# Eight ffn tiles of an attention kernel: transposes moved from TensorE to the DMA engines

**Profiler page.** One profiled execution on the slowest core, in us unless ns is written; L12 is line 12 of the kernel. 1 busy time (PEld: TensorE's weight loads), 2 busy tenths in 40 slices (PEclk: granted clock), 3 DMA queues, 4 the chain that ended last, 5 costly groups with the idle time before them and its releaser, 6 DMA issues.

```text
span 1139.7 us, 19753 instructions
## 1 busy us (share of the span) xinstructions
PE 1130.2 (99%) x6346; PEld 974.8 (86%) x6358; DVE 811.4 (71%) x1753; ACT 769.8 (68%) x2306; POOL 629.2 (55%) x518
## 2 busy tenths in 40 slices
PE   7999999999999999999999999999999999999998
PEld 6888888888888888888888788888888888888886
DVE  7877777777777777688887766656666665656698
ACT  7867677566676766688766566676766677666763
POOL 7854645365544655569656555544655446545433
DMA  8211211111111211224111221110201111020001
GB/s 262 84 34 45 72 43 42 33 48 61 42 43 33 64 36 37 94 79 135 54 58 65 84 67 55 38 47 19 85 2 36 47 38 65 11 70 23 2 6 70
DMA packets 51748, 63.47 MB, mean 56 GB/s; under 512 B 8768, under 2 KB 27584, under 8 KB 51648
## 3 DMA queue, kind: packets, MB, share of 16 engines
q1 hardware_dynamic: 50736, 59.86, 16.8%
q0 software_dynamic: 768, 2.10, 0.6%
q10 hardware_dynamic: 144, 0.26, 0.1%
HBM read 58.01 MB, written 4.19 MB: 55 GB/s over the span
## 4 chain that ended last, share of the span: by engine, by line
PE 99%; DVE 0%; ACT 0%; DMA 0%; issue 0%; DVEq 0%
PE proj L523 15%; PE proj L524 15%; PE proj L525 15%; PE pS L651 9%; PE pO L705 9%; PE pO L706 9%; PE pO L707 9%; PE pV L683 3%; PE pV L684 3%; PE pO L715 3%; PE pT L666 3%; PE proj L537 1%; PE pO L718 1%; PE proj L582 1%; PE proj L576 1%; PE proj L610 0%
## 5 line engine op out<-in xcount | busy, mean ns | idle before, releaser
L889 ACT CAST PS<-pT 64x256 fp32r<-64x256 f32 x256 | 94.1, 367 | 293.9 <-PE pV L684 290.6
L1399 POOL TENSOR_TENSOR t<-t,SIN 128x512 f32<-128x512 f32 x124 | 159.9, 1290 | 185.8 <-ACT t L898 185.2
L523 PE MATMUL proj<-XH,QH 128*128 128x512 f32 x500 | 196.4, 393 | 0.0
L525 PE MATMUL proj<-XH,QL 128*128 128x512 f32 x500 | 194.8, 390 | 0.0
L524 PE MATMUL proj<-XL,QH 128*128 128x512 f32 x500 | 194.6, 389 | 0.0
L705 PE MATMUL pO<-OH,AH 128*128 128x512 f32 x432 | 171.5, 397 | 0.0
L706 PE MATMUL pO<-OL,AH 128*128 128x512 f32 x432 | 169.1, 392 | 0.0
L707 PE MATMUL pO<-OH,AL 128*128 128x512 f32 x432 | 168.4, 390 | 0.0
L1403 POOL TENSOR_TENSOR qT<-qT,t 128x512 f32<-128x512 f32 x124 | 159.9, 1290 | 9.7
L1121 DVE TENSOR_TENSOR qT<-proj,COS 128x512 f32<-128x512 f32 x128 | 88.3, 690 | 94.3 <-PE proj L525 55.6
L976 ACT ACTIVATE pS<-pS,tiny 128x64 f32<-128x64 f32 x504 | 141.2, 280 | 7.2 <-DVE tiny L1304 3.1
(11 more groups left out here) (214 smaller groups left out, 2591.3 us busy)
## 6 DMA issues: line engine op xcount, KB each, us to landing
QR<-wq SPq DMA_DIRECT2D x64, 256.0 KB, 2.7
OR<-wo SPq DMA_DIRECT2D x62, 256.0 KB, 3.1
CR<-ctxT SPq DMA_DIRECT2D x16, 256.0 KB, 5.4
KR<-wk SPq DMA_DIRECT2D x16, 256.0 KB, 2.6
UR<-wv SPq DMA_DIRECT2D x16, 256.0 KB, 3.6
acc<-x SPq DMA_DIRECT2D x15, 256.0 KB, 3.6
out<-acc SPq DMA_DIRECT2D x15, 256.0 KB, 2.0
rawx<-x SPq DMA_DIRECT2D x8, 256.0 KB, 2.8
```

The source lines that it names most:

```text
L523: pe.matmul(dst, lh, rh, start=k == 0, stop=False)
L525: made = pe.matmul(dst, ll, rh, start=False, stop=k == last)
L1399: pool.tensor_tensor(t[:, :], t[:, :], SIN[:, 512 * (s % 2):512 * (s % 2) + 512], ALU.mult).then_inc(g_qs, 1)
```

**Timings so far.**

| | before |
|---|---|
| time, median of 3 runs (lowest to highest) | 1141.97 us (1141.79 to 1142.05) |
| profiled execution: its own time, its span | 1141.51 us, 1139.7 us |
| TensorE busy | 1130.2 us, 99% of the span |
| VectorE, ScalarE, GpSimd busy | 811.4, 769.8, 629.2 us (71%, 68%, 55%) |
| TensorE in the chain that ended last | 99% |
| mean granted TensorE clock | 1.00 of full speed |

**Reference program.**

```python
x = x + _L0_xattn_ref(_layernorm(x, axis=-1), ctx_4096, ctx_4096, pos_BxS2, mask_BxSxS2_ik0, Wq, Wk, Wv, Wo)
x = x + _L0_ffn_ref(_layernorm(x, axis=-1), L0_ffn_kernel, L0_ffn_bias)   # y = inputs @ dequantised(kernel) + bias
```

**Modification.** Tiles 0 to 7 are no longer turned by TensorE. At the end of step n ScalarE and VectorE split the normalised tile as it lies, into the other buffer of `rawx` seen as float16 (512 high and 512 low values in a row), and one transposing DMA transfer of 128 x 1024 float16 (256 KB), issued by SyncE, turns all eight 128 x 128 blocks into `F`. The ffn matmuls wait for that transfer. Tiles 8 to 15 stay as they were.

```diff
@@ bank_uses
-        if n in FFN_AT and not is_last(n):
-            out.append(("f", FFN_AT[n]))
@@
+        def f_split(f):
+            return rawx[:, (f + 1) % 2, :].bitcast(FP16)
@@ sync
+            def turn_split(f):
+                if f:
+                    sp.wait_ge(e_fm, f)
+                else:
+                    sp.wait_ge(e_ct, 16)
+                sp.wait_ge(a_fh, f + 1)
+                sp.wait_ge(v_fl, f + 1)
+                sp.dma_start(F[:, :].rearrange("p (c t) -> p c t", c=8), f_split(f), transpose=True).then_inc(d_ft, 16)
...
+                if n - 1 in FFN_AT and n - 1 < PAIRS:
+                    turn_split(FFN_AT[n - 1])
                 if n - 2 in FFN_AT and n - 2 < PAIRS:
                     store(FFN_AT[n - 2])
@@ tensor
             def ffn_high(f):
                 b = bank(("m", f))
-                pe.wait_ge(a_fh, f + 1)
+                if f < 8:
+                    pe.wait_ge(d_ft, 16 * f + 16)
+                else:
+                    pe.wait_ge(a_fh, f + 1)
...
             def ffn_low(f):
-                pe.wait_ge(v_fl, f + 1)
+                if f >= 8:
+                    pe.wait_ge(v_fl, f + 1)
...
-                if n in FFN_AT and FFN_AT[n] != 8:
+                if is_last(n) and FFN_AT[n] != 8:
                     turn_f(FFN_AT[n])
@@ scalar
+            def f_split_high(f):
+                if f:
+                    act.wait_ge(v_fl, f)
+                else:
+                    act.wait_ge(e_xt, 16)
+                act.wait_ge(v_fn, f + 1)
+                act.copy(f_split(f)[:, 0:512], rawx[:, f % 2, :]).then_inc(a_fh, 1)
...
-                if n - 1 in FFN_AT and FFN_AT[n - 1] != 8:
+                if is_last(n - 1) and FFN_AT[n - 1] != 8:
                     f_high(FFN_AT[n - 1])
...
                     out_high(m - 2)
+                if n in FFN_AT and not is_last(n):
+                    f_split_high(FFN_AT[n])
@@ vector, normalise
-                if i % 8 == 0:
+                if i == 0:
                     dve.wait_ge(e_xt, 16)
-                if i > 1:
-                    dve.wait_ge(e_ft, i - 1)
+                elif i <= 8:
+                    dve.wait_ge(d_ft, 16 * i)
+                elif i > 9:
+                    dve.wait_ge(e_ft, i - 9)
@@ vector
+            def f_split_low(f):
+                dve.wait_ge(a_fh, f + 1)
+                dve.tensor_tensor(f_split(f)[:, 512:1024], rawx[:, f % 2, :], f_split(f)[:, 0:512],
+                                  ALU.subtract).then_inc(v_fl, 1)
...
-                if n - 1 in FFN_AT and FFN_AT[n - 1] != 8:
+                if is_last(n - 1) and FFN_AT[n - 1] != 8:
                     f_low(FFN_AT[n - 1])
...
+                if n in FFN_AT and not is_last(n):
+                    f_split_low(FFN_AT[n])
                 if n - 1 in FFN_AT and not is_last(n - 1):
                     ffn_add(FFN_AT[n - 1])
```

More of the change, by code:

```diff
@@ L242, in build @@
         d_rawx, d_rawm = [sem("d_rawx0"), sem("d_rawx1")], sem("d_rawm")
+        d_ft = sem("d_ft")
         d_cs = [sem(f"d_cs{j}") for j in range(8)]
@@ L838, in x_normalise @@
                 act.activation(x_norm(T), x_source(T), ACT.Identity, bias=x_shift(T), scale=rs).then_inc(a_xn, 1)
+            def f_split_high(f):
[5 more added lines that the diff above has]
+                act.copy(f_split(f)[:, 0:512], rawx[:, f % 2, :]).then_inc(a_fh, 1)
             def f_high(f):
[L841 to L844, removed]
+                act.wait_ge(e_ft, f - 7)
+                if f == 9:
                     act.wait_ge(e_qp, PAIRS)
```

**Outcome.** Run time stayed within half a per cent, down by 0.32%.

| | before | after |
|---|---|---|
| time, median of 8 runs each (lowest to highest) | 1141.78 us (1141.38 to 1142.05) | 1138.18 us (1137.61 to 1138.36) |
| profiled execution: its own time, its span | 1141.51 us, 1139.7 us | 1138.36 us, 1136.2 us |
| TensorE busy | 1130.2 us | 1126.4 us |

The kernel became faster by 3.6 us: the ratio is 0.9968, with a 95% interval of 0.9957 to 0.9979. TensorE's busy time fell by 3.8 us.

A forecast was written before the change was run, and what follows sets the result against it. The prediction took TensorE to bound the kernel almost everywhere, its chain covering 99% of the span. Eight tiles' transposes save 3.6 us: 1141.97 - 3.6 = 1138.3 us; it predicted 1138.4 us, range 1137.4 to 1162.

The forecast's parts named there:

- What bounds the stretch, and the sum: At the step ends TensorE never idles; one tile's four transposes cost 0.45 us, eight tiles 3.6 us, all counting.
- the added transfer is hidden: Between VectorE's low part and the ffn matmuls the transfer has some 6.7 us; a plain one lands in 2.8 us.
- The way to the other side: A transposing transfer of 10 us before the ffn matmuls: TensorE waits 26 us, ending about 1165 us; slower: chance 0.32.
- The bank freed only loosens waits: The bank that the eight tiles' transposes no longer use can only relax waits; no size was given.
- ScalarE and VectorE: as many passes as before: With the split moved to the step's end, both engines keep their pass count; VectorE's subtraction was estimated at 0.69 us.

**Why the prediction was right, and where it was not.**

**What bounds the stretch, and the sum: right.** The prediction was that TensorE bounds the kernel there, that four transposes of an ffn tile cost it 0.45 us, and that eight of them, 3.6 us, all count. The kernel fell from 1141.78 to 1138.18 us, by 3.6 us, and the forecast was 1138.4 us. The main cause is TensorE's own time for the 32 transposes. With four idle transposes, whose results nobody reads, put back into each of the eight steps of the kernel after, and nothing else changed, it took 1141.6 us again, a ratio of 0.9999 to the kernel before. Over the whole stretch, from the scores of the step in which tile 0 is normalised to those of the step in which tile 7 is multiplied, the traces before and after differ by 3.86 us, 0.48 us a tile, where 0.45 was read off one step end. In two of the eight steps the gain also needed the bank that the change freed; that is told below.

**That the added transfer is hidden: right, but in one step by little.** The forecast gave the transfer 6.7 us in every step, worked out from one step, and held that it could take twice a plain transfer's 2.8 us and be in time. In that step the trace after has about 6.2 us (issued at 595.27, first weights of its matmuls loaded at 601.42). It is not the same in every step, and here the step of the reasoning fails. In the last two of the eight, TensorE does no key or value projection between the query projection and the ffn, and the matmuls come sooner. The timeline of the kernel after around the last tile:

```profile
647.94 0.69 DVE L1097 TENSOR_TENSOR rawx<-rawx 128x512 f16<-128x512 f32 x1
...
648.71 1.26 SPq L478 DMA_TRANSPOSE F<-rawx  x1
...
652.15 0.28 PE L704 MATMUL pV<-PL,VS 128*128 128x256 f32 x1
...
652.27 1.04 PE L595 MATMUL proj<-W,F 128*128 128x512 bf16 x4
```

From issue to matmul there are 3.56 us, and the transfer lands in 3.1 us: some 0.45 us are to spare. The tile before has 4.97 us, and tile 3, whose transfer took 4.6 us, the longest of the eight, has 5.48 us (606.14 to 611.62). By these starts a transfer of 5.6 us, twice the plain one, would have been waited for in three of the steps, 0.1 + 0.6 + 2.0 = 2.7 us of the gain as bare waiting (an estimate). So the statement that it could take twice as long and be in time was wrong. The forecast held because the transposing transfer landed in 3.1 us, beside 2.9 us for a plain one; no row of the kernel before showed that, so this part was luck.

**The way to the other side: rightly placed, its price too low.** The danger named was a slow transfer, priced as bare waiting, with an end at about 1165 us; the stated range stopped at 1162 us and so left that end out. With the transfer held back until it landed up to 3.3 us late, TensorE waited 14.3 us in all, and the kernel took 1157.9 us, 19.7 us more than the kernel after. Most of the difference is TensorE's clock: for 3.0 to 3.4 us behind each of the three longest waits it was at 0.50 of full speed, and behind a wait of 3.27 us four matmuls of 1.04 us took 1.87 us.

**"The bank freed only loosens waits": right, but it was more than idle.** In the kernel before with only one transpose of four for each tile, the loading of the next query projection's weights waited 0.36 us in each of the two steps with a key projection, for VectorE to finish with the bank that the projection was to write. There some 0.3 us of the saving were lost in each, and that kernel won 2.3 us instead of 2.7. No weight load in this stretch of the kernel after has such a wait: with one bank use less, the query's bank in those two steps was last used by an earlier query. What the change would have won with all four transposes gone and the bank kept, no run shows.

**ScalarE and VectorE: as many passes as before.** VectorE's new pass took 0.95 us in the step in question (at 594 us), and 0.69 us at the median, where 0.69 us was assumed; the 0.26 us came out of the transfer's spare time.

**What to carry to other kernels.**

Where TensorE runs without a gap, each small operation on it counts in full: read its price from the starts of the matmuls on both sides, not from its listed duration. When work moves to the DMA engines, compare the landing with the time that is left in the shortest of the steps that use it, not in a typical one, and count a missed landing at more than the bare wait, since TensorE's clock may fall with it (here a wait of 3.3 us cost 4.9 us). A buffer that falls away with the work can be part of the gain: look at who waits for the buffer that takes its place in the rotation.

**What the runs showed of the hardware.**

- A transposing transfer of 128 x 1024 float16 from SBUF to SBUF, eight 128 x 128 blocks, landed in 3.1 us, beside 2.9 us for a plain transfer of 256 KB from the chip's memory into `rawx`. Its row in SyncE's queue lasts 1.24 us at the median, where a plain one has 0.33 us. One of the eight landed in 4.6 us; it was issued at 606.14, right behind three transfers of weights issued from 604.75 on. That they delayed it is not shown.
- The 128 x 128 transposes in float32 took TensorE 0.11 us each in a row of four. The Trainium skill, in "VectorE: DVE Perf Modes", section "The three transpose paths", has 390 ns for TensorE and 1309 ns for the DMA for one block in bfloat16. No run here timed one block alone by DMA; in a row both are well below these figures (0.11 us a block in float32 on TensorE, 3.1 us for eight blocks in float16 by DMA).
- With the transfer held back, TensorE waited 3.27 us in one step. Its granted clock was 0.50 (the lower of its two levels, 1.2 of 2.4 GHz) when that wait ended and for the next 3.0 us, and 1.00 after that. After a wait of 2.22 us in another step the clock was first 1.00, then 0.50 from 1.0 us behind the end of the wait, for 3.4 us. In the three steps with waits of 1.84 us it stayed at 1.00, and they grew by 2.0 us.
